# Shorter VectorE work in a fused attention and mixture-of-experts kernel: the roots of the head norms, the key copies, the expert weights, the epsilon

## The chip, the cores and the metric

One core of one Trainium2 chip runs the whole program. The time is the device time of one execution in microseconds; lower is better. The kernel before took 860.29 us (median of three runs, 858.29 to 862.43).

## The reference

The input `x` has 32 batches of 256 rows of 128 values. Each row is normalised to `xn` (layer norm without weights). Two branches read `xn` and are added to `x`:

- Attention with 16 query heads and 4 key and value heads of 8 values. `q` and `k` are root-mean-square normalised per head (`x * rsqrt(mean(x*x) + eps)`), rotated, and `q` is multiplied by a gain per head. The values are multiplied by a sigmoid gate. Each head is split in two halves, each with a causal softmax of its own; the halves are combined with a lambda and multiplied by `Wo`.
- A mixture of 8 experts (128 to 256 to 128, relu): the two largest logits of each row choose two experts, weighted by the softmax over the two.

```
q = _rms_norm(q); k = _rms_norm(k)          # per head of 8 values
...
top_vals, top_idx = jax.lax.top_k(probs, TOP_K)
top_vals = top_vals / jnp.sum(top_vals, axis=-1, keepdims=True)
```

## The kernel before

All five engines run an order written out by hand. The work is a sequence of 32 batches (`seq(b)`), each cut into 10 units of the softmax. In unit `u`, TensorE computes the scores of the next unit (into `sbank`), does a piece of the expert work, one turn in the shared PSUM bank `misc`, and the products with the values (into `pvbank`). ScalarE computes the exponentials (L817). VectorE (`dve`) has its own `seq(b)` with steps k = 0 to 10.

The bank `misc` is used in turns (`misc_steps`): a TensorE turn fills it, VectorE empties it and increments `misc_evacuated`, and only then may the next turn begin. Of batch `b - 1` these are `pv_t` (transposed results, u = 0), `a_t` (3) and `attn_out` (4); of later batches `xn_t` and `proj` (transposes and projections, up to two batches of rows in one batch: u = 1 and 2, 5 and 8); of batch `b + 1` `k_t` (transposed keys, 6) and `q_t` (transposed queries, 7).

On VectorE the preparation of batch `b + 1` is spread over the steps of batch `b` (`prepare`): `squares` at k = 1 (squares, sums per head, and an instruction that scales and adds epsilon, L1168), `head_rms` at k = 2 (the inverse root: a guess by an integer shift, L1047 to L1050, then three rounds of Newton of three instructions on 128x40 values, L1054, L1056, L1058), `rotate` at 4, `k_parts` at 5, `q_parts` at 6, `kT_evacuate` (L1243, PSUM to `kT`) and `gates` at 7, `qT_evacuate` (L1239) and `k_padded` (L1250: two masked copies of `kT` into `kpad`) at 8. `choose(n)` follows each evacuation of a projection (L1142): it finds the two experts of each row, converts their indices (`topf`, L1155) and compares (`hot`, L1157). `gates(b)` also computes the two expert weights of each row of one batch (L1177, L1181, L1184) from an exponential of ScalarE (L849). `combine(n)` (L1295) uses these weights for four multiply-adds per batch, out of a gathered buffer.

Batches form four groups (4, 6, 11, 11) for the experts. When the last batch of a group has its logits, VectorE computes positions (`route`), GpSimd scatters the rows of the group into expert order in DRAM (four DMA instructions a batch, L913), the sync engine loads tiles of 128 rows (L453, L454), TensorE computes them (L707 to L735; ScalarE `hh` L832 and VectorE `hl` L1303 lie between the two matrix products), and GpSimd gathers the results (L928). 156 tiles are spread evenly, six a batch, from the middle of batch 3 to the middle of batch 29. The last gathers (11 batches, 44 instructions) start when the last tile is stored. TensorE must not start `q_t` of a batch before `k_t` has been taken out of `misc`.

The functions with their line numbers:

Of the kernel before, what the change touches and what calls it, by code (L numbers as in the profile page):

```python
# [17 lines left out]
P = 128  # L18
# [30 lines left out]
NEWTON = 3 * 3  # L49
def steps(**counts):  # L50
# [6 lines left out]
TOPS = steps(TOP=T, LDIFF=1, INDEX=T, TOPF=1, HOT=1)  # L57

PREP = steps(SQUARES=1, SUMS=1, MS=1, RMS_GUESS=3, RMS_INV=NEWTON, RG=1, XR=1, ROT=3, KF=1, K_HIGH=1, KP=1, QF=T,
             Q_HIGH=1, QP=1, DEN=2, GATE0=2, GATE1=1)  # L60
STAT_STEPS, TOP_STEPS, PREP_STEPS = STAT["VAR"], TOPS["HOT"], PREP["GATE1"]
# [3 lines left out]
SETUP = steps(CONSTANT_ONE=2, IOTA=8, BLANK=2, EGATE=1, MHALF=1, NMAX=1, QMUL_K=T, VALUE_ONES=10, ID16=1, IDB=1, NEG=3, GNEG=1,  # L65
# [59 lines left out]
for table in (GATHER, COMBINE):  # L125
# [14 lines left out]
              COMPARED=1, COUNTED=1, TABLE=1)  # L140
ROUTE_STEPS = ROUTE["TABLE"]
# [41 lines left out]
def moe_attention_kernel(nc, x, w_proj, wo_a, wo_b, gain, lam_col, w1, b1, w2, b2, cos_t, sin_t, gf_mask, ident, causal_neg, out):  # L183
    ctx = ExitStack()
    with ctx:
# [67 lines left out]
        sq = sb("sq", [P, T, QKH * HD])  # L253
# [11 lines left out]
        kT = sb("kT", [P, S], F16)  # L265
# [7 lines left out]
        topf = sb("topf", [P, T, 2])  # L273
        ldiff = sb("ldiff", [P, NB, T])
        eldiff = sb("eldiff", [P, T])
        wden = sb("wden", [P, T])
# [110 lines left out]
        prep_exp = sem("prep_exp")  # L387
        v_ready = sem("v_ready")
        k_ready = sem("k_ready")
# [124 lines left out]
        def _(pe):  # L514
# [128 lines left out]
            def scores(b, u, general):  # L643
                pe.wait_ge(probs_ready, at(b, UNITS, u + 1))
                if u == 0:
                    pe.wait_ge(misc_evacuated, TURN["q_t", b] + 2)
                    pe.wait_ge(k_ready, at(b, 2, 2))
                score_unit(b, u, general)
# [4 lines left out]
            def exact_maxima(b, current):  # L653
                pe.wait_ge(misc_evacuated, TURN["q_t", b] + 2)
                pe.wait_ge(k_ready, at(b, 2, 2))
# [148 lines left out]
        def _(act):  # L804
# [37 lines left out]
            def prep_exps(b):  # L842
                act.wait_ge(top_step, at(b, TOP_STEPS, TOPS["LDIFF"]))
                if b > 0:
                    act.wait_ge(prep_step, at(b - 1, PREP_STEPS, PREP["GATE1"]))
                nc.scalar.activation(egate[:, 0:3:2, :], proj[b % PROJ][:, :, D + 2 * KV:D + 3 * KV], ACT.Exp, scale=-1.0)
                turned = (a.rearrange("p (g f d) -> p g f d", f=2, d=HALF)[:, :, 1, :] for a in (egate[:, 1, :], proj[b % PROJ][:, 0, NPROJ:PW]))
                nc.scalar.activation(*turned, ACT.Exp, scale=-1.0)
                nc.scalar.activation(eldiff[:], ldiff[:, b, :], ACT.Exp).then_inc(prep_exp, 1)  # L849
# [18 lines left out]
            def seq(b, general):  # L868
                for u in range(UNITS):
# [4 lines left out]
                    if u == 3 and b < LAST:  # L874
                        prep_exps(b + 1)
                    weights_high(b, u)
# [90 lines left out]
        def _(dve):  # L967
# [4 lines left out]
            def constants():  # L972
# [11 lines left out]
                dve.memset(nmaxT[:], 0.0).then_inc(setup, 1)  # L984
                for t in range(T):
                    dve.memset(qmul[:, t, H:QKH], 1.0).then_inc(setup, 1)
# [18 lines left out]
            def gains():  # L1005
# [13 lines left out]
                for t in range(T):  # L1019
                    dve.tensor_scalar(qmul[:, t, 0:H], gsgn[:], SCALE, None, ALU.mult).then_inc(setup, 1)  # L1020
# [23 lines left out]
            def rsqrt(b, y, v, t0, t1, base):  # L1044


# [480 lines left out]
```

## Time and profile before

| | |
|---|---|
| median of three runs | 860.29 us |
| the profiled execution's own time | 862.0 us |
| its span, first to last instruction | 860.2 us |
| TensorE matrix instructions, busy | 697.4 us (81%) |
| VectorE busy | 666.1 us (77%) |
| ScalarE busy | 488.5 us (57%) |
| GpSimd busy | 293.7 us (34%) |
| mean granted clock of TensorE | 0.899 of 2.4 GHz |

Busy times are sums over stretches in which the engine works on at least one instruction. The ends of matrix instructions are modelled. The chain that ended last is the path followed back from the last instruction, at each step to what released it; a microsecond off an instruction that isn't on it can't shorten the run. VectorE instructions that don't wait for each other overlap by some 80 ns, so what one costs is the time from its start to the start of the next.

### The profile page before, as it was taken

The page shows a single profiled execution, that of the slowest core. Times are in us where ns is not written, and L with a number is a line of the kernel's source. Part 1 is how long each engine was busy: PE and PEld are TensorE (multiplying, and loading weights), DVE is VectorE, ACT ScalarE, POOL GpSimd, SP SyncE. Part 2 cuts the span into 40 slices and gives each one's busy share as a digit, 9 for nine tenths or more (in the row PEclk, how much of TensorE's full clock was granted, in tenths as well). Part 3 has the DMA queues.
Part 4 walks back from the last instruction along what each step waited for, and adds up shares of the span by engine and source line. Part 5 has one row for each costly group of instructions (what it writes and reads, how often), then busy time and mean ns, then how long its engine had stood idle before and what let it go on. Part 6 is the DMA issues. An engine that isn't in the chain of part 4 may idle for free.

```text
span 860.2 us, 28626 instructions
## 1 busy us (share of the span) xinstructions
PE 697.4 (81%) x10932; PEld 432.7 (50%) x10932; DVE 666.1 (77%) x2582; ACT 488.5 (57%) x894; POOL 293.7 (34%) x302
## 2 busy tenths in 40 slices
PE   3467588878999998886898889878799999999691
PEld 1233344545655565553564555545455555566340
DVE  5888888878888888884879888856478888877743
ACT  0233525546665565664665556656587777788450
POOL 1400561017300345760022220577264331000774
PEclk9676668999998998997999999989899999999765
DMA  5700046564322343423333333444355544341222
GB/s 155 228 2 1 4 136 203 175 208 154 112 100 96 116 137 117 159 85 134 127 125 112 113 119 108 141 148 151 105 187 169 167 159 149 134 140 63 61 83 61
DMA packets 111589, 106.32 MB, mean 124 GB/s; under 512 B 13252, under 2 KB 86100, under 8 KB 111191
## 3 DMA queue, kind: packets, MB, share of 16 engines
q1 hardware_dynamic: 101960, 87.41, 30.6%
q0 software_dynamic: 8192, 16.79, 6.6%
q8 instruction: 89, 1.46, 0.7%
q14 instruction: 52, 0.43, 0.2%
q10 hardware_dynamic: 1296, 0.23, 0.1%
HBM read 25.34 MB, written 33.04 MB: 68 GB/s over the span
## 4 chain that ended last, share of the span: by engine, by line
DVE 41%; PE 29%; POOL 14%; issue 10%; DMA 3%; ACT 2%; SPq 1%; ACTq 1%; POOLq 0%; DVEq 0%
POOL x_slots L913 9%; PE pvbank L697 7%; POOL yg L928 4%; DVE hl L1303 3%; DVE partial L1295 2%; PE misc L574 2%; PE misc L525 2%; DVE xn L1065 2%; DVE pvs L1268 2%; PE misc L544 2%; DVE rt L1056 2%; DVE rt L1054 2%; PE ybank L730 1%; DVE proj L1142 1%; DVE rinv L1058 1%
## 5 line engine op out<-in xcount | busy, mean ns | idle before, releaser
L817 ACT ACTIVATE probs<-sbank 128x1024 f32<-128x1024 f32 x320 | 326.5, 1022 | 93.6 <-PE sbank L618 33.5
L697 PE MATMUL pvbank<-probs,vw 128*32 128x128 f32 (+1 forms) x6144 | 225.0, 276 | 4.9 <-ACT probs L817 4.8
L928 POOL DMA_INDIRECT yg<-y_slots,pos_i x128 | 124.0, 969 | 170.7 <-DMA y_slots<-y_sb 100.4
L697 PEld LDWEIGHTS pvbank<-probs,vw 128*32 128x32 f32 x6144 | 138.1, 116 | 54.4 <-issue 24.7
L913 POOL DMA_INDIRECT x_slots<-xhl,pos_i x128 | 126.4, 988 | 88.7 <-DVE pos_i L1127 51.2
L827 ACT ACTIVATE y_sb<-ybank,y_scale 128x128 f32<-128x128 f32 x156 | 57.4, 368 | 147.3 <-PE ybank L735 143.4
L900 POOL TENSOR_TENSOR rstd<-vare,mhalf 128x2 f32<-128x2 f32 x32 | 22.4, 703 | 298.7 <-DVE vare L1042 298.0
L1303 DVE SCALAR_TENSOR_TENSOR hl<-hbank,hh 128x256 f16<-128x256 f32 x156 | 65.3, 419 | 57.6 <-ACT hh L832 53.8
L822 ACT ACTIVATE xgT<-ybank 128x256 f16<-128x256 f16 x156 | 60.2, 386 | 44.5 <-PE ybank L707 42.3
L832 ACT ACTIVATE hh<-hbank 128x256 f16<-128x256 f32 x156 | 60.0, 384 | 42.2 <-PE hbank L720 42.2
L718 PE MATMUL hbank<-xgT,wst 128*128 128x128 f16 x312 | 62.7, 225 | 0.0
L735 PE MATMUL ybank<-wst,hl 128*128 128x128 f16 x312 | 62.7, 225 | 0.0
L734 PE MATMUL ybank<-wst,hh 128*128 128x128 f16 x312 | 62.6, 225 | 0.0
L733 PE MATMUL ybank<-wst,hh 128*128 128x128 f16 x312 | 62.5, 225 | 0.0
L719 PE MATMUL hbank<-xgT,wst 128*128 128x128 f16 x312 | 62.3, 224 | 0.0
L720 PE MATMUL hbank<-xgT,wst 128*128 128x128 f16 x312 | 62.3, 224 | 0.0
L525 PE MATMUL misc<-wproj_sb,xnT 128*128 128x232 f32 x128 | 37.6, 421 | 25.2 <-DVE xnT L1070 24.8
L707 PE MATMUL ybank<-id,xg 128*128 128x128 f16 x312 | 45.3, 228 | 13.9 <-DMA wst<-wpack 13.9
L1295 DVE SCALAR_TENSOR_TENSOR partial<-yg,gate,partial 128x128 f32<-128x128 f32 x128 | 39.3, 348 | 21.7 <-DMA yg<-y_slots,pos_i 20.6
L574 PE MATMUL misc<-id,pvs 128*128 128x128 f32 x128 | 23.8, 316 | 38.1 <-DVE pvs L1268 38.1
L618 PE MATMUL sbank<-qT,kpad 32*128 32x512 f16 x256 | 51.6, 400 | 0.0
L730 PE MATMUL ybank<-wst,ones_b 128*128 128x128 bf16 x156 | 36.2, 232 | 18.6 <-DVE hl L1303 18.0
(179 smaller groups left out, 1332.7 us busy)
## 6 DMA issues: line engine op xcount, KB each, us to landing
wst<-wpack SPq DMA_DIRECT2D x156, 288.0 KB
xg<-x_slots SPq DMA_DIRECT2D x156, 64.0 KB
y_slots<-y_sb SPq DMA_DIRECT2D x156, 64.0 KB
x_slots<-zeros_h SPq DMA_DIRECT2D x2, 3264.0 KB, 14.4
out_y<-partial SPq DMA_DIRECT2D x32, 128.0 KB
x_slots<-xhl,pos_i POOLq DMA_INDIRECT x128, 2.3
yg<-y_slots,pos_i POOLq DMA_INDIRECT x128
x_slots<-zeros_h SPq DMA_DIRECT2D x1, 1984.0 KB, 12.3
```

Source lines behind the costliest of these rows:

```text
L697: last = pe.matmul(pvbank[32 * r:32 * r + 32, gp, q0:q0 + nq], window, ring[:, c:c + nq], start=(kind == LOW0 and n == 0), stop=(n == 1 an ...
L718: pe.matmul(o, low, xh, start=True, stop=False)
L719: pe.matmul(o, high, xh, start=False, stop=False)
L720: last = pe.matmul(o, high, xl, start=False, stop=True)
L733: pe.matmul(y_of, hh[j % 2][:, c, :], high, start=False, stop=False)
L734: pe.matmul(y_of, hh[j % 2][:, c, :], low, start=False, stop=False)
L735: last = pe.matmul(y_of, hl[j % 2][:, c, :], high, start=False, stop=(c == HC - 1))
L817: nc.scalar.activation(dst[:], src[:], ACT.Exp).then_inc(probs_ready, 1)
L822: nc.scalar.activation(xgT[j % 2][:], x_of, ACT.Copy).then_inc(xT_done, 1)
L913: pool.indirect_dma_start(x_slots[g], bass.IndirectOffsetOnAxis(ap=pos_i[:, k, c:c + 1], axis=0), xhl[:, n % XR, t, :], None).then_inc(x_s ...
L928: pool.indirect_dma_start(yg[n % YG][:, t, k, :], None, y_slots[g], bass.IndirectOffsetOnAxis(ap=pos_i[:, k, c:c + 1], axis=0))\
L1303: dve.scalar_tensor_tensor(out=hl[j % 2][:], in0=h_of, scalar=0.0, in1=hh[j % 2][:], op0=ALU.max, op1=ALU.subtract).then_inc(hl_done, 1)
```

## The change

- The inverse root starts from the same guess. Then comes one round of third order (four instructions) and one of Newton (three), in place of three rounds of Newton (nine). Constant factors (1/8 for the mean, 3/8) go into `qmul`, once, in the setup.
- Epsilon is a ninth value beside the eight squares of each head (`sq` is 9 wide, the ninth column is written once), so that the sum contains it; the instruction that scaled and added it is gone. The sum reads 360 values a partition instead of 320.
- `k_padded` reads the keys from PSUM. The copy to `kT` is gone, and the bank `misc` is released by the second of the two masked copies. It stands at k = 7, ahead of `gates`; before, only the copy to `kT` stood there and `k_padded` came at k = 8 after `qT_evacuate`.
- The expert weights are computed once a group (`pair_gates`, k = 7 of the batch in which the group is routed; the exponential in `pair_exps` on ScalarE, u = 3), not once a batch.
- `choose` compares with the integer indices directly; the conversion `topf` is gone.

```diff
-        kT = sb("kT", [P, S], F16)
 def rsqrt(b, y, v, t0, t1):
                 dve.tensor_single_scalar(t0.bitcast(I32), v.bitcast(I32), 1, ALU.arith_shift_right).then_inc(prep_step, 1)
-                dve.tensor_scalar(t1, v, -0.5, None, ALU.mult).then_inc(prep_step, 1)
+                dve.tensor_scalar(t1, v, -0.5 * 9.0 / 64.0, None, ALU.mult).then_inc(prep_step, 1)
...
-                for n in range(NEWTON // 3):
-                    dve.tensor_tensor(t0, y, y, ALU.mult).then_inc(prep_step, 1)
-                    dve.tensor_tensor(t0, t0, t1, ALU.mult).then_inc(prep_step, 1)
-                    dve.scalar_tensor_tensor(out=y, in0=t0, scalar=1.5, in1=y, op0=ALU.add, op1=ALU.mult)\
-                       .then_inc(prep_step, 1)
+                dve.tensor_tensor(t0, y, y, ALU.mult).then_inc(prep_step, 1)
+                dve.tensor_tensor(t0, t0, v, ALU.mult).then_inc(prep_step, 1)
+                dve.scalar_tensor_tensor(out=t0, in0=t0, scalar=-10.0 / 3.0, in1=t0, op0=ALU.add, op1=ALU.mult).then_inc(prep_step, 1)
+                dve.scalar_tensor_tensor(out=y, in0=t0, scalar=5.0, in1=y, op0=ALU.add, op1=ALU.mult).then_inc(prep_step, 1)
+                dve.tensor_tensor(t0, y, y, ALU.mult).then_inc(prep_step, 1)
+                dve.tensor_tensor(t0, t0, t1, ALU.mult).then_inc(prep_step, 1)
+                dve.scalar_tensor_tensor(out=y, in0=t0, scalar=1.5, in1=y, op0=ALU.add, op1=ALU.mult).then_inc(prep_step, 1)
 def squares(b):
-                dve.tensor_tensor(sq[:], qk, qk, ALU.mult).then_inc(prep_step, 1)
+                dve.tensor_tensor(sq[:, :, :, 0:HD], qk, qk, ALU.mult).then_inc(prep_step, 1)
...
-                dve.tensor_scalar(ms[:], ms[:], 1.0 / HD, RMS_EPS, ALU.mult, ALU.add).then_inc(prep_step, 1)
 def choose(n):
-                dve.tensor_copy(topf[:], topi[:, :, 0:2]).then_inc(top_step, 1)
 def gates(b):
-                dve.tensor_scalar(wden[:], eldiff[:], 1.0, None, ALU.add).then_inc(prep_step, 1)
-                dve.reciprocal(gate[:, 0, two], wden[:]).then_inc(prep_step, 1)
-                dve.tensor_tensor(gate[:, 1, two], gate[:, 0, two], eldiff[:], ALU.mult).then_inc(prep_step, 1)
+            def pair_gates(g):
+                t0, t1 = T * BATCH0[g], T * BATCH0[g + 1]
+                dve.wait_ge(pair_exp, g + 1)
+                dve.tensor_scalar(wden[:, 0:t1 - t0], eldiff[:, t0:t1], 1.0, None, ALU.add).then_inc(route_step, 1)
+                dve.wait_ge(route_step, at(g, ROUTE_STEPS, ROUTE["GATE_DEN"]))
+                dve.reciprocal(gate[:, 0, t0:t1], wden[:, 0:t1 - t0]).then_inc(route_step, 1)
+                dve.wait_ge(route_step, at(g, ROUTE_STEPS, ROUTE["GATE0"]))
+                dve.tensor_tensor(gate[:, 1, t0:t1], gate[:, 0, t0:t1], eldiff[:, t0:t1], ALU.mult).then_inc(route_step, 1)
-            def kT_evacuate(b):
+            def k_padded(b):
                 dve.wait_ge(kT_psum, at(b, 1, 1))
-                dve.tensor_copy(kT[:], misc16[:, 0:S]).then_inc(misc_evacuated, 1)
-                k = kT[:].rearrange("p (t a k) -> p t a k", t=T, a=2)
+                k = misc16[:, 0:S].rearrange("p (t a k) -> p t a k", t=T, a=2)
                 for f in range(2):
-                    dve.tensor_scalar(keys(pair(b), slice(0, P), slice(0, T), f), k, fm_sb[:, f:f + 1], None, ALU.mult)\
-                       .then_inc(k_ready, 1)
+                    last = dve.tensor_scalar(keys(pair(b), slice(0, P), slice(0, T), f), k, fm_sb[:, f:f + 1], None, ALU.mult)
+                last.then_inc(misc_evacuated, 1)
 def prepare(b, k):
                 if k == 7:
-                    kT_evacuate(b)
+                    k_padded(b)
                     gates(b)
                 if k == 8:
                     qT_evacuate(b)
-                    k_padded(b)
 def routing(b, k):
+                    if (b, k) == (COUNT_SLOT[g] + 1, 7):
+                        pair_gates(g)
```

## Rows read from the trace of the kernel before

**Rows 1.** The page, the chain that ended last, by engine.
```profile
DVE 41%; PE 29%; POOL 14%; issue 10%; DMA 3%; ACT 2%; SPq 1%; ACTq 1%; POOLq 0%; DVEq 0%
```

**Rows 2.** Busy time by stretch: PE, PEld, DVE, ACT, POOL, granted clock, DMA share, GB/s.
```profile
213.00:327.00 114.00, 101.94 (x1566) 65.47 (x1566) 97.21 (x400) 67.57 (x130) 29.23 (x33) 0.93 0.33 113
...
393.00:542.00 149.00, 128.20 (x2114) 82.05 (x2115) 120.50 (x485) 91.77 (x176) 21.69 (x24) 0.98 0.36 120
...
615.00:796.00 181.00, 170.65 (x3000) 108.57 (x3000) 142.31 (x505) 139.00 (x269) 42.60 (x44) 0.98 0.44 147
```

**Rows 3.** Waits of TensorE, whole run: us in total, times, longest us.
```profile
PE misc L574 <- DVE pvs L1268: 38.1, 29, 6.9
PE misc L525 <- DVE xnT L1070: 24.8, 13, 6.3
PE ybank L730 <- DVE hl L1303: 18.0, 24, 4.7
...
PE misc L580 <- DVE proj L1142: 7.1, 8, 1.1
```

**Rows 4.** Chain of waits by line, 239 to 257.2, 393 to 542, 682 to 691.
```profile
by line: DVE hl L1303 7.8%; DVE xn L1065 5.7%; issue 5.4%; DVE xhl L1082 4.7%; DVE qp L1235 3.8%; DVE xnT L1070 3.7%; PE misc L574 3.5%; DVE rt L1056 3.5%; DVE rt L1054 3.5%; DVE rinv L1058 3.4%; DVE pvs L1268 3.3%; DVE proj L1142 3.3%; DVE
...
by line: PE pvbank L697 8.4%; DVE hl L1303 5.0%; issue 4.8%; DVE partial L1295 3.3%; DVE xn L1065 2.8%; PE misc L574 2.6%; DVE pvs L1268 2.5%; DVE proj L1142 2.5%; PE misc L544 2.4%; DVE pinv L1273 2.3%; DVE xhl L1082 2.3%; DVE rt L1054 2.1
...
by line: DVE partial L1295 27.5%; DVE hl L1303 12.2%; DVE rt L1054 7.1%; DVE rt L1056 7.0%; issue 6.8%; DVE xr L1203 5.7%; DVE ra L1206 5.5%; DVE rb L1209 5.4%; DVE rinv L1058 5.1%; ACT hh L832 4.4%; DVE aT L1280 3.7%; DVE partial L1284 3.7
```

**Rows 5.** The same chain in order of time: pieces of L1056, start us, us.
```profile
46.22 0.21 DVE rt L1056
...
300.88 0.21 DVE rt L1056
...
641.47 0.21 DVE rt L1056
...
747.48 0.21 DVE rt L1056
```

**Rows 6.** VectorE in order of time, batch 7: start us, us, instruction.
```profile
244.40 0.18 DVE L1168 TENSOR_SCALAR ms<-ms 128x40 f32<-128x40 f32 x1
244.59 0.42 DVE L1303 SCALAR_TENSOR_TENSOR hl<-hbank,hh 128x256 f16<-128x256 f32 x1
...
245.78 0.20 DVE L1054 TENSOR_TENSOR rt<-rinv 128x40 f32<-128x40 f32 x1
246.01 0.20 DVE L1056 TENSOR_TENSOR rt<-rt 128x40 f32<-128x40 f32 x1
...
249.21 0.17 DVE L1155 CAST topf<-topi 128x4 f32<-128x4 uint32 x1
249.42 0.19 DVE L1157 TENSOR_TENSOR hot<-iota,topf 128x32 bf16<-128x32 f32 x1
...
256.73 0.28 DVE L1243 COPY kT<-misc 128x256 f16<-128x256 f16 x1
256.93 0.16 DVE L1177 TENSOR_SCALAR wden<-eldiff 128x2 f32<-128x2 f32 x1
256.99 0.20 DVE L1178 TENSOR_SCALAR gden<-egate 128x96 f32<-128x96 f32 x1
```

**Rows 7.** Two lines' instructions: duration ns min/median/max, first and last start us.
```profile
L1250 DVE TENSOR_SCALAR kpad<-kT,fm_sb x64: 273/286/479, 28.2 to 818.9; 128x256 f16<-128x256 f16 x64
...
L1070 DVE COPY xnT<-misc x32: 403/416/425, 12.6 to 524.0; 128x256 f32<-128x256 f32 x32
```

**Rows 8.** Order of time, batch 24: key transposes, their copy, query transposes.
```profile
692.27 0.28 PE L551 MATMUL misc<-id,kp 128*128 128x128 f16 x2
...
693.29 0.28 DVE L1243 COPY kT<-misc 128x256 f16<-128x256 f16 x1
...
693.62 0.62 PE L544 MATMUL misc<-id,qp 128*128 128x128 f16 x8
```

**Rows 9.** The chain of waits by line, 542 to 615.
```profile
by line: POOL x_slots L913 57.3%; issue 23.2%; POOL yg L928 10.5%; DMA x_slots<-xhl,pos_i 5.1%; DMA wst<-wpack 3.3%; SPq L451 0.6%; SPq L453 0.4%; POOLq L909 0.2%; SPq L454 0.1%; POOLq L924 0.0%; SPq L450 0.0%
```

**Rows 10.** GpSimd in order of time: start us, us, instruction [idle before <-releaser].
```profile
372.25 0.71 POOL L900 TENSOR_TENSOR rstd<-vare,mhalf 128x2 f32<-128x2 f32 x1 [2.70 <-DVE vare L1042]
...
796.49 0.94 POOL L928 DMA_INDIRECT yg<-y_slots,pos_i  x1 [83.37 <-DMA y_slots<-y_sb]
...
851.75 0.94 POOL L928 DMA_INDIRECT yg<-y_slots,pos_i  x1 [0.30 <-issue]
```

More of the change, by code:

```diff
@@ L272, in moe_attention_kernel @@
         topi = sb("topi", [P, T, 8], U32)
-        topf = sb("topf", [P, T, 2])
         ldiff = sb("ldiff", [P, NB, T])
-        eldiff = sb("eldiff", [P, T])
-        wden = sb("wden", [P, T])
+        eldiff = sb("eldiff", [P, NT])
+        wden = sb("wden", [P, MOST])
         hot = sb("hot", [P, 2, NT, NE], BF16)
@@ L875, in seq @@
                         prep_exps(b + 1)
+                    if u == 3 and b - 1 in COUNT_SLOT:
+                        pair_exps(COUNT_SLOT.index(b - 1))
                     weights_high(b, u)
@@ L1042, in ln_stats, with rsqrt, after @@
                 dve.tensor_scalar(vare[:, n % 4, :], mv[:, n % 4, :, 1], LN_EPS, None, ALU.add).then_inc(stat_step, 1)
[L1044 removed]
+            def rsqrt(b, y, v, t0, t1):
+                def after(name, k):
+                    dve.wait_ge(prep_step, at(b, PREP_STEPS, PREP[name] + k))
                 dve.tensor_single_scalar(t0.bitcast(I32), v.bitcast(I32), 1, ALU.arith_shift_right).then_inc(prep_step, 1)
[L1048 to L1049 removed]
+                dve.tensor_scalar(t1, v, -0.5 * 9.0 / 64.0, None, ALU.mult).then_inc(prep_step, 1)
+                after("SUMS", 2)
@@ new lines, in rsqrt @@
+                dve.tensor_tensor(t0, y, y, ALU.mult).then_inc(prep_step, 1)
+                after("RMS_GUESS", 1)
+                dve.tensor_tensor(t0, t0, v, ALU.mult).then_inc(prep_step, 1)
+                after("RMS_GUESS", 2)
+                dve.scalar_tensor_tensor(out=t0, in0=t0, scalar=-10.0 / 3.0, in1=t0, op0=ALU.add, op1=ALU.mult).then_inc(prep_step, 1)
+                after("RMS_GUESS", 3)
+                dve.scalar_tensor_tensor(out=y, in0=t0, scalar=5.0, in1=y, op0=ALU.add, op1=ALU.mult).then_inc(prep_step, 1)
@@ L1061, in ln_apply @@
+                after("THIRD", 0)
+                dve.tensor_tensor(t0, y, y, ALU.mult).then_inc(prep_step, 1)
+                after("THIRD", 1)
+                dve.tensor_tensor(t0, t0, t1, ALU.mult).then_inc(prep_step, 1)
+                after("THIRD", 2)
+                dve.scalar_tensor_tensor(out=y, in0=t0, scalar=1.5, in1=y, op0=ALU.add, op1=ALU.mult).then_inc(prep_step, 1)
             def ln_apply(n):
```

60 lines of the change are left out of this document (27 added, 33 removed).

## The prediction

> **What bounds the kernel now.** I read the chain of waits first, then busy times by stretch, then the waits of TensorE, then VectorE's order of time in single batches. VectorE holds 41% of the chain, TensorE 29%, GpSimd 14% [rows 1]. So work off VectorE can count, but only where the chain passes through it, and no more than TensorE has room for.
>
> The run falls into stretches. From 0 to 327 us and from 393 to 542 the chain alternates: in each batch VectorE runs without a pause from the reciprocal of step 0 to the copy of the keys at step 7, then TensorE leads to the end of the batch. The three rounds for the roots lie on the VectorE part; in the batch from 239 us they are 10.4% of 18.2 us, 1.9 us [rows 4]. From 615 to 796 TensorE is busy 94% of the time (170.65 of 181 us) [rows 2], and the chain enters VectorE only for a piece in the middle of a batch, in which the roots stand ahead of the multiply-adds of `combine` (rt and rinv 19.2% of 9 us) [rows 4]. From 327 to 393 and from 542 to 615 the scatters of a group hold the chain: in the second, GpSimd and its issue time are 91% of it [rows 9]. The main loop runs beside them and TensorE waits for the tile at the end anyway, so what is saved there is lost. From 796 the end is fixed: 44 gathers, one each 1.29 us (796.49 to 851.75, 43 steps), then the last combine and store [rows 10]. Only what comes before 796 moves the end.
>
> TensorE has little room in some stretches. Its waits for VectorE are 38.1 us for `pvs`, 24.8 for `xnT`, 18.0 for `hl`, 7.1 for `proj` [rows 3]. The one for `pvs` follows the layer statistics that start after an expert tile of TensorE itself, and nothing the change shortens stands between: it stays. From 213 to 327 TensorE is idle 12.1 us in all [rows 2], and five such waits at the mean of 1.3 us (38.1 / 29) [rows 3] make half of it.
>
> **The change part by part.** Prices are from start to start on VectorE, in batch 7 [rows 6].
> - Two instructions fewer for the roots: 246.01 - 245.78 = 0.23 each, 0.47 a batch. The new forms have the same shape and operands of the same kind.
> - The scaling instruction: 0.19. The sum over nine instead of eight adds 40 values; L1070 moves 256 in 0.42 with its fixed part [rows 7], so they cost between nothing and 40 x 0.0016 = 0.07, and I take 0.04. The 9-wide write of the squares I take at nothing: nearest is the same multiply without gaps; at worst 0.1 a batch.
> - `topf`: 249.42 - 249.21 = 0.21 for each batch of rows, `hot` the same with integer input (0 to 0.05 more).
> - Three instructions for the expert weights: 0.06 for one that nothing waits for (256.99 - 256.93), some 0.2 for the three. They stand behind the key copy, where TensorE leads: worth nothing after the first batch. `pair_gates` adds three dependent small ones, 0.6, four times; two of these (batches 2 and 5) are on the VectorE part: -1.2. One exponential a batch less on ScalarE, which isn't on the path there: nothing.
> - The key copy. Off VectorE goes 0.20 (256.93 - 256.73). But the query transposes of TensorE, queued behind the key transposes, now wait for two masked copies instead of one plain copy, and the value products, the tile and the next scores are queued behind them. If a masked copy from PSUM goes like the one from SBUF (0.29, the second 0.20 behind the first), the pair is done 0.49 after its start, 0.21 later than `kT` (0.28). If it goes like the 32-bit copy out of PSUM (0.42, the second 0.33 behind), 0.75, that is 0.47 later [rows 7]. I take 0.21, since `kT` itself, 16 bits out of PSUM, takes 0.28, like the SBUF form; 0.26 more is the other end, and the lower end is 0.1 (if the second overlaps more). There is no cover for it: in batch 24 the copy ends at 693.57 and the transposes start at 693.62 [rows 8]; and the copy can't move forward, since the `hl` ahead of it waits for ScalarE and so for TensorE.
>
> The Trainium skill (VectorE: DVE Perf Modes, the section on the TRN2 errata) gives a larger fixed cost for a source in PSUM than for one in SBUF, 120 against 58 cycles at 0.96 GHz. By that each masked copy would be 65 ns longer, an estimate from that page, and the sum below smaller by 1.3 to 2.6 us. The rows show no such difference between the two 16-bit forms (0.28 from PSUM, 0.29 from SBUF) [rows 6, 7], so the sum goes without it.
>
> How often each stands on the chain, from its pieces in order of time: L1056 has 3 pieces in the first batch, 24 between 41 and 327 (first 46.22, last 300.88), 15 from 393 to 542 and 18 from 615 to 796 (first 641.47, last 747.48), so three for each of 1, 8, 5 and 6 batches [rows 5]. In the same lists the scaling instruction stands 1, 9, 6 and 0 times, `topf` 1, 12, 6 and 0 times.
>
> **Sum.**
> - Start: everything is serial on VectorE. 0.47 + 0.19 - 0.04 + 0.21 + 0.2 (weights) - 0.21 = 0.8.
> - 35 to 132 (2 rounds' worth, 3 scalings, 5 `topf`, 1 key copy): 0.94 + 0.57 - 0.12 + 1.0 - 0.21 - 0.6 = 1.6.
> - 132 to 213 (3, 3, 3, 3): 1.41 + 0.57 - 0.12 + 0.6 - 0.63 - 0.6 = 1.2.
> - 213 to 327 (3, 3, 4, 4): 1.8 on the chain, but TensorE has next to no room; I take 1.0.
> - 327 to 393: fixed, but for the 2.70 us in which GpSimd waits for the statistics of batch 11 [rows 10]: they come earlier by one batch's saving, 0.7.
> - 393 to 542 (5, 6, 6, 3): 2.35 + 1.14 - 0.24 + 1.2 - 0.63 = 3.8. Here TensorE waits for `proj` and `xnT` some 2 us a batch, and the saving stands right ahead of both.
> - 542 to 615: 0.
> - 615 to 796: 6 x 0.47 = 2.8, against 8 batches x (0.21 - 0.04) = 1.4 for the later query transposes: 1.4.
> - After 796: 0.
> Together 10.5 us, to be taken from the profiled execution's own 862.0: 851.5. That execution stands 1.7 above the median of the runs, so the median after is 849.8; I say 850.
>
> **The rivals.**
> - *Masked copies at the 32-bit rate.* 0.26 more at each of 20 places (1, 1, 3, 4, 3, 8): 5.2 us, 855. For it: source in PSUM with a scalar per partition isn't in the trace. Against: the plain 16-bit copy. The same time results if TensorE's lack of room eats half of the VectorE saving.
> - *The clock.* TensorE was granted 0.93 of its clock from 213 to 327, so at half clock (1.2 instead of 2.4 GHz) for 14% of that time, 16 us, which cost some 8; 0.98 from 393 to 542 cost 3 more [rows 2]. The half-clock stretches follow the waits for `pvs` and `xnT`. If a shorter wait keeps the full clock in half of them, 5 us more: 845. Against: the `pvs` wait, the longest, doesn't change. The Trainium skill (TensorE: Matmul & The Clock Gate, Part 1) says that the throttled state is the default and activity releases it; by that denser TensorE work can only help.
> - *Slower: the released bank comes too late.* VectorE's saving reaches TensorE only before 132 us (2.4), since elsewhere TensorE is the bound, and the masked copies take the 32-bit rate. Then each of 18 batches that have expert tiles and lie clear of the scatter stretches loses up to 0.47 - 0.04 = 0.43 at the query transposes [rows 8], together 7.7. 860.3 + 7.7 - 2.4 = 866. It decides once the saving that reaches TensorE is under 0.4 us a batch. For it: 94% busy after 615. Against: the waits for `proj` and `hl` on the chain.
> - *The change does not save what it says*, because the 9-wide write, the wider sum and the integer compare take back the 0.66 a batch: no change, 860.
>
> **How the numbers follow.** Forecast 0.50; 32-bit rate or half the saving 0.25; clock 0.14; slower 0.06; no saving 0.05. A measurement of this kernel tells 0.5% (4.3 us) from no change, so faster means under 856.0. The forecast and the clock are faster, and half of the 855 case: 0.76 in all; 0.17 within 0.5%; slower 0.07. The range goes from 843.5, into the clock case, to 857.5, past the 32-bit case.
>
> **What would show it.** Right: seven root instructions after the guess instead of nine, 0.23 apart; masked copies of about 0.29 with the second 0.20 behind; query transposes 1.5 us after the key transposes where it was 1.35; shorter waits for `proj` and `hl`; the tile waits at the end of the two scatter stretches longer; the last 44 gathers as long as before. Wrong: masked copies of 0.42; waits for `proj` and `hl` unchanged, which would say that they hang on something other than VectorE's backlog; or a changed count of half-clock stretches that outweighs the rest.

## The result, and the profile after

| | median us | runs, lowest to highest | ratio to before, 95% |
|---|---|---|---|
| before | 860.61 | 14, 858.29 to 862.73 | |
| after | 854.12 | 14, 851.92 to 862.25 | 0.9942, 0.9917 to 0.9968 |

The change makes the kernel 6.5 us faster (0.6%); forecast were 10.5 us. The profiled execution took 854.13 us with a span of 852.3, so 7.9 us less than the profiled one of before. Runs of one kernel spread here with TensorE's granted clock: the four of `after` above 858 us have 0.879 to 0.889, all others 0.890 or more; medians are compared throughout.

The chain of waits of `after`, by engine, answers to [rows 1]: VectorE has fallen from 41% to 37%, TensorE has risen from 29% to 33%.

```profile
DVE 37%; PE 33%; POOL 15%; issue 10%; ACT 2%; DMA 2%; ACTq 0%; SPq 0%; POOLq 0%; DVEq 0%
```

Busy time by stretch answers to [rows 2] (PE, PEld, DVE, ACT, POOL, granted clock, DMA share, GB/s):

```profile
213.00:327.00 114.00, 99.04 (x1596) 64.58 (x1594) 95.58 (x378) 69.63 (x130) 31.07 (x35) 0.97 0.34 115
393.00:542.00 149.00, 132.29 (x2140) 84.89 (x2139) 118.91 (x454) 93.06 (x178) 24.99 (x28) 0.96 0.37 122
615.00:796.00 181.00, 170.44 (x3058) 107.89 (x3058) 137.71 (x449) 140.21 (x262) 47.36 (x50) 1.00 0.44 143
```

The waits of TensorE answer to [rows 3] (us in total, times, longest):

```profile
PE misc L574 <- DVE pvs L1279: 43.5, 31, 7.1
PE misc L525 <- DVE xnT L1084: 21.3, 11, 6.1
PE misc L544 <- DVE kpad L1261: 16.4, 28, 3.5
PE ybank L728 <- DVE hl L1315: 13.7, 9, 5.4
PE ybank L705 <- DMA wst<-wpack: 11.6, 3, 7.8
...
PE misc L580 <- DVE proj L1166: 2.5, 5, 0.6
```

The waits for `proj` and `hl` are shorter by 4.6 and 4.3 us, as the prediction wanted. The one for `pvs`, of which it said that it stays, is longer by 5.4 us (38.1 to 43.5). New is the third line: TensorE waits for the masked key copies 28 times, 16.4 us. The view leaves out waits under 0.15 us; behind the plain copy of before it shows 6:

```profile
PE misc L544 <- DVE kT L1243: 8.5, 6, 3.4
```

VectorE in order of time, batch 7, the roots; answers to [rows 6]:

```profile
247.16 0.17 DVE L1055 TENSOR_SCALAR rt<-ms 128x40 int32<-128x40 int32 x1
...
247.67 0.20 DVE L1061 TENSOR_TENSOR rt<-rinv 128x40 f32<-128x40 f32 x1
247.90 0.20 DVE L1063 TENSOR_TENSOR rt<-rt,ms 128x40 f32<-128x40 f32 x1
...
249.07 0.20 DVE L1073 SCALAR_TENSOR_TENSOR rinv<-rt,rinv 128x40 f32<-128x40 f32 x1
```

Seven instructions from L1061 to L1073, 0.23 apart, where nine stood: the saving per batch is the predicted one. The masked copies answer to [rows 7] (duration ns min/median/max, first and last start):

```profile
L1261 DVE TENSOR_SCALAR kpad<-misc,fm_sb x64: 335/342/352, 26.4 to 807.8; 128x256 f16<-128x256 f16 x64
```

From SBUF the same instruction took 286 ns. GpSimd's last gathers answer to [rows 10]; 788.73 to 843.88 is 55.15 us for 43 steps, before it was 55.26:

```profile
788.73 0.97 POOL L933 DMA_INDIRECT yg<-y_slots,pos_i  x1 [82.67 <-DMA y_slots<-y_sb]
...
843.88 0.94 POOL L933 DMA_INDIRECT yg<-y_slots,pos_i  x1 [0.30 <-issue]
```

### The profile page after: what moved, and what is told of

Its sections match the earlier page's. It is cut to its first block, busy times and chain, and to the rows that moved or that the text cites. A ratio compares the mean times of both kernels' runs of the same rounds, so it can differ in the third digit from the quotient of the medians.

```text
span 852.3 us, 28354 instructions
## 1 busy us (share of the span) xinstructions
PE 690.6 (81%) x10932; PEld 431.2 (51%) x10932; DVE 637.3 (75%) x2339; ACT 486.5 (57%) x866; POOL 295.2 (35%) x302
## 4 chain that ended last, share of the span: by engine, by line
DVE 37%; PE 33%; POOL 15%; issue 10%; ACT 2%; DMA 2%; ACTq 0%; SPq 0%; POOLq 0%; DVEq 0%
POOL x_slots L918 10%; PE pvbank L695 7%; POOL yg L933 5%; DVE hl L1315 4%; PE misc L525 3%; DVE partial L1307 2%; PE misc L574 2%; DVE pvs L1279 2%; PE misc L544 2%; ACT hh L830 2%; PE ybank L728 2%; DVE xn L1079 2%; DVE kpad L1261 1%; DVE qp L1251 1%; PE hbank L716 1%
## 5 line engine op out<-in xcount | busy, mean ns | idle before, releaser
L695 PE MATMUL pvbank<-probs,vw 128*32 128x128 f32 (+1 forms) x6144 | 221.8, 273 | 5.2 <-ACT probs L815 4.8
L1307 DVE SCALAR_TENSOR_TENSOR partial<-yg,gate,partial 128x128 f32<-128x128 f32 x128 | 39.3, 349 | 28.7 <-issue 13.9
L525 PE MATMUL misc<-wproj_sb,xnT 128*128 128x232 f32 x128 | 39.4, 438 | 23.5 <-DVE xnT L1084 21.3
L574 PE MATMUL misc<-id,pvs 128*128 128x128 f32 x128 | 22.8, 307 | 43.5 <-DVE pvs L1279 43.5
L705 PE MATMUL ybank<-id,xg 128*128 128x128 f16 x312 | 44.7, 225 | 11.6 <-DMA wst<-wpack 11.6
L728 PE MATMUL ybank<-wst,ones_b 128*128 128x128 bf16 x156 | 36.2, 232 | 14.8 <-DVE hl L1315 13.7
```

Source lines behind the costliest of these rows:

```text
L525: pe.matmul(misc[:, t * PW:t * PW + NPROJ], xnT[:, t * P:(t + 1) * P], wproj_sb[:], start=True, stop=True)
L695: last = pe.matmul(pvbank[32 * r:32 * r + 32, gp, q0:q0 + nq], window, ring[:, c:c + nq], start=(kind == LOW0 and n == 0), stop=(n == 1 an ...
```

## The experiments

Theories. **A**: the key part costs because TensorE's query transposes, and all that is queued behind them, start later. **C**: it costs because VectorE does more ahead of the gates and of the query copy, on which TensorE's second projection waits. **L**: part of the loss is a pause of TensorE in batch 0 that goes with the layout of the program. **K** (later): masked copies from PSUM cost by their kind. Theories E and F came later and are told in the expectations. Each time is the median of 4 to 12 runs. In brackets stands its ratio to the kernel before, run in the same set, with the 95% interval. The kernel before had 861.72 us in the set of after_again to e3, 861.01 in that of e4 to e7, and 860.25 to 860.38 in the later three, so a difference of 1 us between kernels of different sets says little. "Half clock" is a granted clock of 1.2 instead of 2.4 GHz. First come the changed kernel again, the change without its key part, and two parts alone.

**after_again**, the changed kernel unchanged.

> The changed kernel once more, for a second trace and more times. In its first trace it stands 1.7 us BEHIND the kernel before when batch 0 ends and 2.5 behind at 213 us, and 7.9 ahead at the end; until 213 us TensorE was granted half clock for about 96 us against 79. If that early loss belongs to the change, the second trace shows it again (first pvs copy at about 68.3 us, against 66.6). If it is chance of the clock and of one pause of TensorE at 37 us (1.90 us, released by nothing), the first pvs copy moves to 66 or earlier and the order of the half-clock stretches differs. Time: 853 to 855 either way.

853.65 us (0.9905, 0.9883 to 0.9927). The first copy of the attention comes at 67.8 us (68.3 in the first trace, 66.6 before): the early loss is no accident of one trace.

**e1_keys_back**, the change without its key part (plain copy `kT` in step 7, masked copies from `kT` in step 8, TensorE's wait for them in `scores`):

```diff
-                    k_padded(b)
+                    kT_evacuate(b)
                     gates(b)
                 if k == 8:
                     qT_evacuate(b)
+                    k_padded(b)
```

> The changed kernel with the key part undone: plain copy to kT at step 7, masked copies from SBUF at step 8. Theory A (the later release of the bank eats the gain: the masked copies from PSUM are done 0.60 us after their start, the plain copy after 0.28, and the query transposes follow them in every batch): query transposes back to 1.34 us after the key transposes, and 0.32 us times some 20 batches off, about 848. Rival B (TensorE has no room for VectorE's saving, so it doesn't matter when the bank comes free): 853 to 855, unchanged.

845.8 us (0.9818, 0.9794 to 0.9842), and in a second set of runs 845.55 (below). Against the medians of the result table the other parts are worth 14.8 us and the key part costs 8.3; within the set of this run (861.72 and 853.65) it is 15.9 and 7.9. This version beats both kernels.

**e2_only_roots**, the kernel before with the new root rounds alone (nine instructions become seven).

> The kernel before with the new root formula alone (seven instead of nine instructions after the guess). By my sum 0.47 us in each of 20 batches on the chain: 851. Rival B (TensorE's lack of room): 1 to 4 us, 857 to 859.

854.76 us (0.9921, 0.9902 to 0.994): the roots give 6 to 7 us.

**e3_only_keys**, the kernel before with the key part alone.

> The kernel before with the key part alone. Theory A: slower, 0.32 us later query transposes in some 20 batches against nothing gained on the chain, 865 to 867. Rival: the transposes wait, but the scores that follow have slack, or the VectorE time saved (0.2 a batch) makes up for it: 859 to 862.

867.06 us (1.0057, 1.0037 to 1.0077). Alone the key part costs 5.3 us within the set (6.4 against the 860.61 of the result table). So most of its price doesn't need the rest of the change.

**e4_weights_back**, e1 with the expert weights once a batch again, ahead of the gates' sigmoid:

```diff
                 dve.tensor_scalar(gden[:], egate[:], 1.0, None, ALU.add)
+                dve.tensor_scalar(wden[:], eldiff[:], 1.0, None, ALU.add)
                 dve.reciprocal(gsig[:], gden[:])
+                dve.reciprocal(gate[:, 0, two], wden[:])
```

> The kernel with keys undone (845.8), and the expert weights computed once a batch again: three small VectorE instructions and one on ScalarE more per batch. By my prediction they stand where TensorE leads and are worth nothing: 845 to 847. Rival: they stand ahead of the copy of the queries, which TensorE's second projection waits for, and cost their 0.2 us there: 849 to 851.

847.62 us (0.9861, 0.9834 to 0.9888), 1.8 above e1 (3.7 by the two ratios), between the two expectations and within both spreads. In the trace the query copy ends 4.00 us behind the start of the key transposes (e1: 3.80) and the projection starts at 4.06 (3.90).

**e5_topf_eps_back**, e1 with the conversion `topf` and the scaling instruction back:

```diff
+                dve.tensor_copy(topf[:], topi[:, :, 0:2])
...
+                dve.tensor_scalar(ms[:], ms[:], 1.0, HD * RMS_EPS, ALU.mult, ALU.add)
```

> The kernel with keys undone (845.8), with the conversion of the indices and the scaling instruction back. My sum: 19 x 0.20 and 16 x 0.15, 6.2 us, 852. Rival (TensorE's lack of room): half of it, 849.

855.51 us (0.9942, 0.992 to 0.9964). These two small instructions are worth 9.7 us in this place, more than either side expected; the prediction had 6.4. By the traces most of it, 7 us, arises in batches 1 to 5. Up to 215 us this kernel has 105.8 us at half clock and e1 has 81.9.

**e6_masks_early**, e1 with the masked copies, still from SBUF, right behind the plain copy:

```diff
                     kT_evacuate(b)
+                    k_padded(b)
                     gates(b)
                 if k == 8:
                     qT_evacuate(b)
-                    k_padded(b)
```

> The kernel with keys undone, but the two masked copies (from SBUF) at step 7, right behind the plain copy and ahead of the gates, where the changed kernel has them. Bank released by the plain copy, 0.28 us after its start. Theory A (it is the release of the bank that costs): as fast as with keys undone, 845 to 847. Rival C (it is the 0.4 us of masked copies ahead of gates and of the copy of the queries): most of the loss comes back, 850 to 853.

853.93 us (0.9923, 0.9901 to 0.9946). Here the bank is released as early as in e1, and the loss is there all the same. At first I read this as proof for theory C in the changed kernel too. The next runs show that it was not.

**e7_scalar_kT**, e1 with the plain key copy moved to ScalarE, behind the `relu` of unit 6.

> The kernel with keys undone, and the plain copy of the keys done by ScalarE between relu and the exponential of unit 7, not by VectorE behind its queue. Theory A: the bank is free some 0.86 us after the key transposes instead of 1.24, so the transposes wait for TensorE alone (1.34 in every batch), and VectorE does 0.20 less: 841 to 844. Rival: the exponential comes 0.38 later and the value products wait for it: 846 to 852.

845.24 us (0.9818, 0.9779 to 0.9857; six runs, 838.10 to 849.52), as e1, though the query transposes and the projection behind them start 0.14 us earlier. Theory A wanted 841 to 844. So 0.14 us won at this place bought nothing that these runs can tell.

**e8_after_gates_later**, the changed kernel with one line moved:

```diff
                     k_padded(b)
-                    gates(b)
                 if k == 8:
                     qT_evacuate(b)
+                    gates(b)
```

> The changed kernel with one move: the gate instructions of a unit stand behind the query copy instead of ahead of it; the key copies stay masked copies from PSUM. Theory C (what VectorE does ahead of the query copy sets when TensorE's second projection starts in the two-row batches): with the gates (about as much time as the masked copies add) out of the way most of the 8 us against the kernel with the key copies back returns, 846 to 849 us. Theory A (TensorE pays only for the later release of the key bank, 0.3 us a batch): the release is no earlier, so 851 to 854 us, as the changed kernel.

852.38 us (0.9894, 0.9859 to 0.9928; six runs, 846.37 to 857.11). Theory C wanted 846 to 849. Four views in order of time show why it fails. First the changed kernel in a batch of rows (start us, us, instruction, idle before):

```profile
282.90 0.28 PE L551 MATMUL misc<-id,kp 128*128 128x128 f16 x2
284.04 0.60 DVE L1261 TENSOR_SCALAR kpad<-misc,fm_sb 128x256 f16<-128x256 f16 x2
...
284.69 0.62 PE L544 MATMUL misc<-id,qp 128*128 128x128 f16 x8 [0.39 <-DVE kpad L1261]
284.79 0.75 DVE L1199 RECIPROCAL gsig<-gden 128x96 f32<-128x96 f32 x1
286.32 0.69 DVE L1255 COPY qT<-misc 128x1024 f16<-128x1024 f16 x1
...
287.10 0.42 PE L525 MATMUL misc<-wproj_sb,xnT 128*128 128x232 f32 x1
```

The kernel with the key copies back (e1), same place:

```profile
275.24 0.28 PE L553 MATMUL misc<-id,kp 128*128 128x128 f16 x2
276.38 0.28 DVE L1263 COPY kT<-misc 128x256 f16<-128x256 f16 x1
...
276.72 0.62 PE L546 MATMUL misc<-id,qp 128*128 128x128 f16 x8
...
278.34 0.69 DVE L1259 COPY qT<-misc 128x1024 f16<-128x1024 f16 x1
...
279.13 0.42 PE L527 MATMUL misc<-wproj_sb,xnT 128*128 128x232 f32 x1
```

The one with the masks early (e6):

```profile
280.93 0.28 PE L553 MATMUL misc<-id,kp 128*128 128x128 f16 x2
...
282.41 0.62 PE L546 MATMUL misc<-id,qp 128*128 128x128 f16 x8
...
284.55 0.69 DVE L1259 COPY qT<-misc 128x1024 f16<-128x1024 f16 x1
...
285.30 0.46 PE L527 MATMUL misc<-wproj_sb,xnT 128*128 128x232 f32 x1 [0.31 <-DVE qT L1259]
```

And the changed kernel with the gates behind (e8):

```profile
280.22 0.28 PE L551 MATMUL misc<-id,kp 128*128 128x128 f16 x2
...
282.02 0.62 PE L544 MATMUL misc<-id,qp 128*128 128x128 f16 x8 [0.39 <-DVE kpad L1261]
282.68 0.69 DVE L1255 COPY qT<-misc 128x1024 f16<-128x1024 f16 x1 [0.71 <-PE misc L544]
...
284.43 0.41 PE L525 MATMUL misc<-wproj_sb,xnT 128*128 128x232 f32 x1
```

The same over batches 4 to 10, medians from the traces in us behind the start of the key transposes (q: query transposes start; c: query copy ends; p: second projection starts):

| kernel | q | c | p | p - q | p - c |
|---|---|---|---|---|---|
| before | 1.48 | 4.00 | 4.05 | 2.57 | 0.05 |
| after | 1.79 | 4.11 | 4.21 | 2.42 | 0.10 |
| e1 keys back | 1.49 | 3.80 | 3.90 | 2.41 | 0.10 |
| e3 only keys | 1.80 | 4.32 | 4.38 | 2.58 | 0.06 |
| e6 masks early | 1.48 | 4.32 | 4.37 | 2.89 | 0.05 |
| e7 ScalarE copy | 1.34 | 3.60 | 3.76 | 2.42 | 0.16 |
| e8 gates later | 1.80 | 3.15 | 4.22 | 2.42 | 1.07 |
| e9 keys back, gates later | 1.48 | 2.83 | 3.89 | 2.41 | 1.06 |
| e14 late release | 1.68 | 3.99 | 4.09 | 2.41 | 0.10 |

Two things start the projection, and the later one counts: 2.41 us of TensorE's own work behind the query transposes, or the end of the query copy. In before, e3 and e6 it is the copy (p - c 0.05, p - q above 2.5), and in e6's row the wait is named: `0.31 <-DVE qT`. In the changed kernel it is TensorE's own work. So e8 moves the copy forward by 0.96 us and the projection stays at 4.22. For the start of the projection theory C holds in e6 and falls in the changed kernel; A holds there. What a later start is worth over the whole run is another question, taken up below.

**e9_gates_later**, e1 with the gates behind the query copy and the masked copies.

> The changed kernel with the key copies back to a plain copy and masked copies from SBUF, and in addition the gates behind the query copy and the masked copies. Theory C: the query copy ends earlier by the gates' time, 0.2 to 0.4 us in each of 17 two-row batches where the projection waits on it: 841 to 845 us against 845.8. Theory A: nothing changes in the release of the key bank, 845 to 847 us. Rival: the gates come late for the sigma or the scatter's first step and the gain goes: 846 to 849.

847.41 us (0.9844, 0.9823 to 0.9865). The copy ends 0.97 us earlier than in e1 and the projection stays at 3.89 (table), since e1's projection doesn't wait for the copy. Only the rival's side of the expectation was met.

**e11_scalar_kT_gates_later**, e7 with the gates behind as well.

> The changed kernel with the plain key copy on ScalarE, the masked copies from SBUF and the gates behind the query copy. Theory C: VectorE then has nothing of the unit ahead of the query copy but the wait for its bank, so this is the lowest of the set, 836 to 843 us (the kernel with the key copy on ScalarE alone gave 845.2, its undisturbed half of runs 838 to 844). Theory A: as that kernel, 843 to 846 us.

845.24 us (0.9831, 0.9807 to 0.9855). Theory C wanted 836 to 843. My best candidate brings nothing over e1.

**e10_wait_kept**, the changed kernel with one wait of TensorE back, which is always met when it is reached:

```diff
                 if u == 0:
+                    pe.wait_ge(kT_psum, at(b, 1, 1))
                     pe.wait_ge(misc_evacuated, TURN["q_t", b] + 2)
```

> The changed kernel with one wait of TensorE restored that is always met when it is reached (on the key copy, in the first scores of a batch). Theory L (the pause of 1.9 to 2.4 us at the second scores of batch 0, which nothing in the trace releases, hangs on how TensorE's instructions are laid out or fetched): the pause goes and the time falls by about 2 us, 851 to 852 us. Theory N (the pause has another cause, in what the first batch waits for): pause and time stay, 853 to 855 us.

856.96 us (0.9962, 0.9938 to 0.9986; 11 runs, 852.76 to 862.71). The pause did not go; it moved from behind the first value products to ahead of them and took 3.3 us instead of 1.9. What I expected was wrong, but a pause that moves with one added instruction is hardly a wait for data.

The next six runs were for what was then open, the loss in the first batches.

**e1_again**, e1 as the control.

> The kernel with the key copies back once more, unchanged, as the control beside the next three: 844 to 848 us, first copy of batch 0's attention at 65 to 66.5 us of the trace.

845.55 us (0.9823, 0.9796 to 0.985), first copy at 65.7.

**e12_psum_masks_first6** and **e13_psum_masks_from6**, e1 with the masked copies from PSUM in batches 0 to 5 alone, and in all others alone (`b >= 6`):

```diff
             def kT_evacuate(b):
                 dve.wait_ge(kT_psum, at(b, 1, 1))
+                if b < 6:
+                    k = misc16[:, 0:S].rearrange("p (t a k) -> p t a k", t=T, a=2)
...
+                    last.then_inc(misc_evacuated, 1)
+                    return
```

> The kernel with the key copies back, but in batches 0 to 5 the masked copies are made straight from PSUM as in the changed kernel. Theory E (the loss of 5 us up to batch 5 belongs to these batches): 849 to 852 us, batch 5's attention copy 4 us later than the control's. Theory A (only the release, 0.3 us a batch): 847 to 848.5 us. Theory L (the pause of 2 us near 38 us goes with the whole program's layout): the pause may go and with it 2 us.

> The mirror image: batches 0 to 5 with the plain copy and masked copies from SBUF, all later ones with masked copies from PSUM. Theory E: only the later batches' share is left, 2 to 3 us: 848 to 849 us. If the loss is 0.3 us in each of 26 later batches: 852 to 854 us.

e12: 848.71 us (0.9863, 0.9835 to 0.9891), 3.2 above the control. e13: 853.19 us (0.9909, 0.9875 to 0.9943), 7.6 above it, far over the 2 to 3 of theory E and inside the 852 to 854 that 0.3 us for each later batch would give. The traces say that this agreement is partly luck. The span of e13 is 9.0 to 9.5 us longer than those of e1's two traces. Of this, 3.4 to 3.9 us are there by the first attention copy and 1.4 to 2.0 arise in batches 1 to 5, although the two kernels make the same copies there, but for the last (the keys of batch 6, made in batch 5). For all later batches 3.1 to 4.7 are left. TensorE in order of time in e12, whose batch 0 has the masked copies from PSUM:

```profile
35.13 1.08 PE L701 MATMUL pvbank<-probs,vw 128*32 128x128 f32 x16 [0.32 <-ACT probs L821]
36.15 0.61 PE L600 MATMUL sbank<-idb,neg 64*128 64x512 bf16 x2
```

In e13, whose batch 0 is that of the control:

```profile
36.30 0.85 PE L701 MATMUL pvbank<-probs,vw 128*32 128x128 f32 x9 [0.32 <-ACT probs L821]
39.45 0.65 PE L701 MATMUL pvbank<-probs,vw 128*32 128x128 f32 x7 [2.31 <-issue]
```

And in the changed kernel:

```profile
35.85 1.08 PE L695 MATMUL pvbank<-probs,vw 128*32 128x128 f32 x16 [0.31 <-ACT probs L815]
38.83 0.61 PE L598 MATMUL sbank<-idb,neg 64*128 64x512 bf16 x2 [1.90 <-issue]
```

The pause stands in e13 between the ninth and the tenth of sixteen like matmuls, where the program has no wait at all, and it is there without any changed copy in batch 0 and absent with one. So it goes with the program, as theory L has it, and not with the key copies. The DMA queue of instructions, 30 to 41 us, first the changed kernel, then e12 (packets, MB, share):

```profile
q8 instruction: 3, 0.05, 2.0%
```

```profile
q8 instruction: 2, 0.03, 1.2%
```

All five traces with the pause (after, after_again, e8, e10, e13) have a third packet in that time (the first at 30 to 31.3 us, the second at 36 to 37.3, the third at 39.5 to 40.6). Without the pause it comes at 42.3 us or later, e3 and the later e15 (37.1) apart. In the five the pause ends 1.22 to 1.35 us behind the landing of the second packet (in `after` 36.62 + 0.95 = 37.57, then 38.83). e3 has the third packet at 40.4 us and a pause of 0.42 us only.

**e14_release_late**, e1 with the plain key copy made twice, the second releasing the bank:

```diff
+                dve.tensor_copy(kT2[b % 2][:], misc16[:, 0:S])
                 dve.tensor_copy(kT[:], misc16[:, 0:S]).then_inc(misc_evacuated, 1)
```

> The kernel with the key copies back, in which the plain key copy is made twice and only the second releases the bank: the query transposes start some 0.2 us later, no copy changes in kind, and VectorE has 0.2 us more of work ahead of the query copy. Theory A (the price is the delay of the release): two thirds of the changed kernel's loss against the control, 4 to 6 us: 850 to 852 us, projection 0.2 us later (4.10 us behind the key transposes). Rival K (the masked copies from PSUM cost by their kind, at the port or the memory): hardly any loss, 845 to 848 us.

848.54 us (0.9865, 0.9831 to 0.9898), 3.0 above the control. The transposes start at 1.68 and the projection at 4.09, as theory A has them; 3.0 us lies in the gap between the two expectations, and the interval reaches into both. So a delay of 0.2 us seems to cost something without masked copies from PSUM, but this kernel also has 0.2 us more of VectorE work a batch. That the delay makes two thirds of the loss isn't shown, and theory K isn't ruled out for the rest.

**e15_fill_later** and **e16_keys_back_fill_later**, the changed kernel and e1 with the zero fills of the slot tables behind the last loads of x:

```diff
-            zero(0)
             load_x(3)
-            zero(1)
             sp.wait_ge(w_split, 2 + 3)
             load_x(4)
             load_x(5)
+            zero(0)
+            zero(1)
```

> The changed kernel with the zero fills of the first two slot tables issued behind the last loads of x instead of ahead of them. Theory F (TensorE's pauses of 5.7 us before the first scores and of 1.9 us behind them are instruction loads that wait for full DMA engines): both pauses shrink, together by 4 to 7 us, and the time falls to 847 to 850 us. Rival N (the pauses come from something else): they stay, 852 to 855 us.

> The kernel with the key copies back and the same move of the fills. Theory F: 4 to 6 us under 845.6, so 840 to 842 us, and the gap between this kernel and the changed kernel with the fills moved is the price of the key part without the pause, about 6 us. Rival N: 844 to 847 us.

e15: 859.75 us (0.9998, 0.9982 to 1.0014). e16: 853.55 us (0.9919, 0.9894 to 0.9944). Both are slower by 6 to 8 us than without the move, against both expectations, and still the pauses shrink as theory F has it. First the DMA engines of the changed kernel from 34 to 36 us (PE, PEld, DVE, ACT, POOL, granted clock, DMA share, GB/s):

```profile
34.00:36.00 2.00, 1.69 (x12) 0.46 (x14) 1.97 (x2) 1.23 (x2) 1.94 (x2) 0.50 1.10 333
```

They are full, and in e15 they are idle in the stretch in which TensorE pauses there:

```profile
28.00:30.00 2.00, 0.00 (x0) 0.00 (x0) 1.89 (x8) 0.00 (x0) 0.00 (x0) 0.50 0.00 0
```

TensorE's waits in the changed kernel, 30 to 41 us:

```profile
PE sbank L602 <- issue: 5.7, 1, 5.7
PE sbank L598 <- issue: 1.9, 1, 1.9
```

and e15 in order of time:

```profile
30.74 0.40 PE L602 MATMUL sbank<-idb,neg 64*128 64x256 bf16 x2 [2.74 <-issue]
...
32.86 1.08 PE L695 MATMUL pvbank<-probs,vw 128*32 128x128 f32 x16 [0.32 <-ACT probs L815]
33.87 0.61 PE L598 MATMUL sbank<-idb,neg 64*128 64x512 bf16 x2
```

The chain of waits runs through both. With the fills moved, the second packet of instructions comes at 31.33 instead of 36.62 us, the pause of 5.66 us is 2.74, the one of 1.9 is gone, and the first attention copy comes at 65.2 instead of 68.3. The first packet shows the cause best. With the fills moved it starts within 0.03 us of the moment at which TensorE stops (27.98 and 27.99 in e15, 28.78 and 28.81 in e16). In the 18 traces with the fills at their place it starts 1.75 to 3.15 us after TensorE has stopped. In all 20 the pause ends 1.5 to 1.8 us behind its landing. But SyncE now issues the fills at 105.84 us, ahead of the first expert tiles:

```profile
105.84 8.33 SPq L441 DMA_DIRECT2D x_slots<-zeros_h  x2
141.49 0.34 SPq L453 DMA_DIRECT2D xg<-x_slots  x1
```

The first tile is loaded at 141.49 instead of 134.08, and batch 3 ends 3.6 us later than in the changed kernel though batch 2 ended 5.3 us earlier. I had priced the pause and not what stands behind the moved transfers in their queue. The pair gives one thing more: with the second pause gone from both, e15 is still 6.2 us above e16, as expected (about 6). In the traces 7.1 us of the 7.5 between the spans come behind batch 3, 0.25 us a batch on average. They aren't spread evenly: 4.3 of them lie in batches 21 to 29, where e16 took 180.6 us and the two traces of e1, with the same copies, 184.0 and 184.9. So a good part of them is the spread between traces.

## Why the prediction was wrong

*What bounds the kernel, and the stretches*: right. The last 44 gathers take as long as before, work saved on VectorE shortens the waits for `hl` and `proj`, and the scatter stretches give back what is saved in them (the wait for the tile: 11.6 us, which was 13.9; I had expected it longer).

*All terms but the key copy*: right in sum, 14.7 us forecast, 14.8 measured (860.6 to 845.8). In parts they were off: the roots alone 6 to 7 instead of 9.4 (0.47 at 20 places), `topf` and the scaling instruction 9.7 instead of 6.4, the weights some 2 to 4, by runs that overlap, instead of a loss of 1.0 (0.2 won at the start, 1.2 lost to `pair_gates`). That the sum comes out so close is partly luck. Of the weights I had said that they stand behind the key copy, where TensorE leads. They do, but they also stand ahead of the query copy, on which the projection of before waits (p - c 0.05). The parts don't add up singly, since the first one taken out moves the waits.

*The key copy*: this step failed. Its term in the sum was 0.21 us at 20 places, 4.2 us. Measured are 7.9 to 8.3 us against e1, and 5.3 to 6.4 for the key part alone. The shortfall of the whole forecast, 10.5 against 6.5 us, is this term.
- The size of the delay. The pair of masked copies is done 0.60 us after its start, not 0.49 (342 ns instead of 286, and the second 0.26 behind the first instead of 0.20). The query transposes start 0.31 us later in batches 4 to 10 (1.48 to 1.79) and 0.28 later in batches 21 to 29 (1.34 to 1.62). At 20 places 0.31 makes 6.2 us, 2.0 more than the term had. I had argued from the plain copy, whose 0.28 us from PSUM shows no surcharge. That was another kind of instruction than the masked copy, and it misled. The Trainium skill (VectorE: DVE Perf Modes, the section on the TRN2 errata) gives 120 against 58 cycles, 65 ns an instruction as an estimate. The runs have 56, so they agree with the page that I set aside.
- The number of places. TensorE's own queue carries the delay on to the projection and to the attention copy, also in batches that I hadn't counted. That copy comes 9.74 us behind the key transposes in e1 and 10.06 in the changed kernel (batches 4 to 10), and 6.65 and 6.93 (21 to 29). In batches 11 to 20 there is no difference (7.89 and 7.76 in e1's two traces, 7.85 and 7.83). How much of it reaches the end isn't shown, as the next table says.
- The first batches. Up to the end of batch 5 the part costs 4.7 to 7.3 us, by two traces of each kernel. 1.7 to 2.7 of them are there by the first attention copy, about as much as the pause of 1.9 to 2.4 us. No row of before could have told of it, since it goes with the program and not with the copies. In batches 1 to 5 e12, which has no such pause, loses 3.1 to 3.7 us, about 0.7 a batch, more than the delay itself; e13, whose copies there are unchanged but for the last, loses 1.4 to 2.0, at 99.0 us of half clock up to 215 us against 81.9.

In us from the traces (two each for e1 and the changed kernel); a batch is counted from attention copy to attention copy:

| kernel | first attention copy | batches 1 to 5 | batches 6 to 29 | half clock in 6 to 29 |
|---|---|---|---|---|
| e1 keys back | 66.2, 65.7 | 143.4, 142.8 | 573.0, 574.4 | 58.0, 61.4 |
| after | 68.3, 67.8 | 147.5, 146.4 | 575.4, 575.1 | 44.4, 41.0 |
| e13 from batch 6 | 69.6 | 144.9 | 578.1 | 47.8 |
| e16 keys back, fills moved | 66.0 | 152.2 | 570.9 | 54.6 |
| e15 after, fills moved | 65.2 | 154.3 | 577.0 | 51.2 |

A delay of 0.28 us in each of the 24 batches from 6 to 29 would be 6.7 us. The changed kernel loses 0.8 to 2.4 there, e13 3.7 to 5.1, and e15 some 6 against e16. The changed kernel also spends 14 to 20 us less at half clock there than e1, e15 only 3 less than e16. So less half clock may hide the delay in the changed kernel; no run holds the clock fixed, so this is argued and not shown.

*The rivals*. "Masked copies at the 32-bit rate" gave 855 and is nearest to the result, yet by another way: the pair takes 0.60, not 0.75. The slower rival named the right place, the bank released too late, and supposed 0.43 us a batch where 0.31 were measured, but was wrong in that VectorE's saving wouldn't reach TensorE: without the key part 14.8 us of it do. The clock went both ways: up from 213 to 327 (0.93 to 0.97) and from 615 (0.98 to 1.00), down from 393 to 542 (0.98 to 0.96) and in the first 215 us (78.9 us at half clock, then 95.6 and 85.3 in two traces).

**Open**: why the first batches pay more than the delay (the half clock goes with it in some traces, not in e14: 79.5 us up to 215 us against 81.9 in e1, and 146.6 us from batch 0 to 5 against 142.8); why e3 has the instruction packet and hardly the pause; why e7 gains nothing from an earlier start; and how the 8 us divide between the pause, the delay, the clock and the kind of the copies. That the key part costs them is shown by e1 and e3, and that it starts the query transposes and the projection later is shown by the table; that this delay makes the whole price isn't.

## What to carry to other kernels

An instruction that releases a buffer is priced at its end, and at each queue behind it: look for the other engine's next instructions and write down for each what it waits for last. Where two conditions lie within 0.1 us, as the query copy and TensorE's own work do here, an edit can change which of them counts, and a second experiment must move each alone before the first is read as proof. A transfer that is moved takes its place in its queue along.

## What the runs showed of the hardware

A masked copy (16 bits, a scalar per partition, 256 elements) takes 342 ns from PSUM and 286 from SBUF; the second starts 0.26 and 0.20 us behind the first. The plain 16-bit copy of the same bank takes 0.28 us.

TensorE stops with nothing that releases it while the DMA engines are full: 4.7 to 6.1 us ahead of the first scores in all 18 traces with the fills at their place, and 1.9 to 3.3 us more in five as the fills end, in e13 in the middle of like matmuls. With the fills moved away the first pause is 2.6 to 2.7 us and the second is gone. The instruction packet that comes with the first pause starts as TensorE stops when the DMA engines are idle, and 1.75 to 3.15 us later when they are full. The trace doesn't name the engine for which a packet is meant, but these times fit no other reading that I have: transfers that nobody waits for delayed TensorE's instructions.
